# A rotary projection: splitting the rotated heads before the turn instead of behind it

## The diff under test

The split moves ahead of the turn. ScalarE rounds the rotated heads in SBUF to the fp16 high piece, VectorE subtracts it from the rotated heads in SBUF to make the low piece, TensorE turns both pieces in fp16 (eight turns instead of four) into one PSUM bank, and ScalarE copies both turned pieces out in one instruction. The four steps stand 2, 3, 4 and 5 banks behind the matmuls. The ring of rotated heads has four buffers instead of two. The loops of VectorE, ScalarE and TensorE are written out; GpSimd and SyncE keep theirs. The turns at the start of the stage use two banks of the projection.

```diff
+ROTS = 4
+HIGH, LOW, TURN, KEEP = 2, 3, 4, 5
...
-        rot = m.sb("rot", [P, 2, HPB, D1])
+        rot = m.sb("rot", [P, ROTS, HPB, D1])
+        rot_pieces = m.sb("rot_pieces", [P, ROTS, 2, HPB, D1], F16)
+        identh = m.sb("identh", [P, P], F16)
...
-        turned_ps = m.ps("rot_ps", [P, 2, CHUNK])
-        nd = NormedPieces(m, k, turned_ps)
+        turned_ps = m.ps("rot_ps", [P, 2, 2 * CHUNK], F16)
+        nd = NormedPieces(m, k, qkv_ps[:, 0:2, :])
...
-                sp.wait_ge(qk_low, 2 + (c + 1) * NR - (ROT - 1 - r))
+                sp.wait_ge(kept, 2 + (c + 1) * NR - (ROT - 1 - r))
...
+        entries = [(t, n) for t in range(TILES) for n in range(BANKS1)]
+
+        def behind(at, lag):
+
+            if 0 <= at - lag < len(entries) and entries[at - lag][1] < ROT:
+                return entries[at - lag]
+            return None
...
         def _(dve):
...
+            dve.tensor_copy(identh[:, :], k.ident[:, :]).then_inc(ident_made, 1)
...
+            for at in range(len(entries) + TURN):
+                bank = entries[at] if at < len(entries) else None
+                if bank is not None and bank[1] < ROT:
+                    t, n = bank
+                    g = t * ROT + n
+                    dve.wait_ge(done, t * BANKS1 + n + 1)
+                    dve.wait_ge(rot_ready, g + 1)
+                    for tab, out in ((cos, xc), (sin, xs)):
+                        dve.scalar_tensor_tensor(
+                            out=out[:, g % 2, :, :, :].rearrange("p h a w -> p (h a) w"),
+                            in0=qkv_ps[:, n, :].rearrange("p (h a w) -> p (h a) w", h=HPB, a=2),
+                            scalar=1 / W_SCALE, in1=bcast(tab[:, t:t + 1, :], [P, 2 * HPB, D1 // 2]),
+                            op0=ALU.mult, op1=ALU.mult).then_inc(scaled, 1)
+                    dve.wait_ge(scaled, (g + 1) * 2)
+                    dve.sem_inc(freed, 1)
...
-                    if rotated is not None:
-                        j, r = rotated
-                        t, g = i * (2 * PT) + j, j * ROT + r
-                        high, low = (qk[:, j // PT, r * HPB:(r + 1) * HPB, e, j % PT * P:(j % PT + 1) * P]
-                                     for e in range(2))
-                        dve.wait_ge(qk_high, t * ROT + r + 1)
-                        dve.tensor_tensor(low, turned_ps[:, g % 2, :].rearrange("p (h t) -> p h t", h=HPB), high,
-                                          ALU.subtract).then_inc(qk_low, 1)
...
+                if behind(at, LOW):
+                    t, r = behind(at, LOW)
+                    g = t * ROT + r
+                    dve.wait_ge(qk_high, g + 1)
+                    dve.tensor_tensor(rot_pieces[:, g % ROTS, 1, :, :], rot[:, g % ROTS, :, :],
+                                      rot_pieces[:, g % ROTS, 0, :, :], ALU.subtract).then_inc(qk_low, 1)
...
         def _(pool):
...
-                            pool.wait_ge(rot_turned, t * ROT + n + 1)
-                            out = rot[:, g % 2, :, :].rearrange("p h (a w) -> p h a w", a=2)
+                            pool.wait_ge(qk_low, t * ROT + n + 1)
+                            out = rot[:, g % ROTS, :, :].rearrange("p h (a w) -> p h a w", a=2)
...
         def _(act):
...
-                        act.activation(qk[:, j // PT, r * HPB:(r + 1) * HPB, 0, j % PT * P:(j % PT + 1) * P],
-                                       turned_ps[:, g % 2, :].rearrange("p (h t) -> p h t", h=HPB),
-                                       ACT.Copy).then_inc(qk_high, 1)
+            for at in range(len(entries) + KEEP):
+                if behind(at, HIGH):
+                    t, r = behind(at, HIGH)
+                    g = t * ROT + r
+                    act.wait_ge(rot_ready, 2 + g + 1)
+                    act.wait_ge(rot_turned, g + 1)
+                    act.activation(rot_pieces[:, g % ROTS, 0, :, :], rot[:, g % ROTS, :, :], ACT.Copy) \
+                       .then_inc(qk_high, 1)
+                if at < len(entries) and entries[at][1] == ROT:
+                    t, n = entries[at]
+                    act.wait_ge(done, t * BANKS1 + n + 1)
+                    act.wait_ge(v_stored[t % 2], t // 2 * 16 + 16)
+                    act.activation(v[:, t % 2, :, 0:D1], qkv_ps[:, n, :].rearrange("p (g d) -> p g d", g=G1),
+                                   ACT.Copy, scale=1 / W_SCALE).then_inc(v_high, 1)
+                if behind(at, KEEP):
+                    t, r = behind(at, KEEP)
+                    g, b, cols = t * ROT + r, t // PT % 2, slice(t % PT * P, (t % PT + 1) * P)
+                    if r == 0 and t % PT == 0:
+                        act.wait_ge(stored[b], (t // (2 * PT) + 1) * 32 * ROT)
+                    act.wait_ge(rot_turned, ROTS + g + 1)
+                    act.activation(qk[:, b, r * HPB:(r + 1) * HPB, :, cols],
+                                   turned_ps[:, g % 2, :].rearrange("p (e h t) -> p h e t", e=2, h=HPB),
+                                   ACT.Copy).then_inc(kept, 1)
...
         def _(pe):
...
+            pe.wait_ge(ident_made, 1)
+            for at in range(len(entries) + TURN):
+                if at < len(entries):
+                    t, n = entries[at]
+                    pe.wait_ge(freed, at + 1)
+                    for step, (kt, (px, pw)) in enumerate(product(range(KD), PRODUCT)):
+                        ins = pe.matmul(qkv_ps[:, n, :], nd.xT[:, px, kt, t * P:(t + 1) * P],
+                                        w[:, pw, kt, n * CHUNK:(n + 1) * CHUNK], start=(step == 0),
+                                        stop=(step == KD * len(PRODUCT) - 1))
+                    ins.then_inc(done, 1)
+                if behind(at, TURN):
+                    t, r = behind(at, TURN)
+                    g = t * ROT + r
+                    pe.wait_ge(qk_low, ROTS + g + 1)
+                    pe.wait_ge(kept, g + 1)
...
+                    for e in range(2):
                         for h in range(HPB):
-                            ins = pe.transpose(turned_ps[:, g % 2, h * P:(h + 1) * P], rot[:, g % 2, h, :],
-                                               k.ident[:, :])
-                        ins.then_inc(rot_turned, 1)
+                            first = (e * HPB + h) * P
+                            ins = pe.transpose(turned_ps[:, g % 2, first:first + P], rot_pieces[:, g % ROTS, e, h, :],
+                                               identh[:, :])
+                    ins.then_inc(rot_turned, 1)
```

More of the change, by code:

```diff
@@ L1360, in qkv1 @@
         rot_turned = m.sem("rot_turned")
+        ident_made = m.sem("ident_made")
+        kept = m.sem("kept")
         qk_high = m.sem("qk_high")
@@ L1415, in _ @@
             dve.sem_inc(freed, BANKS1)
-            dve.sem_inc(qk_low, 2)
+            dve.sem_inc(qk_low, ROTS)
+            dve.tensor_copy(identh[:, :], k.ident[:, :]).then_inc(ident_made, 1)
             nd.norm(dve)
             dve.wait_ge(loaded, 32)
[L1419 to L1443, removed]
-                    if rotated is not None:
-                        j, r = rotated
-                        t, g = i * (2 * PT) + j, j * ROT + r
-                        high, low = (qk[:, j // PT, r * HPB:(r + 1) * HPB, e, j % PT * P:(j % PT + 1) * P]
-                                     for e in range(2))
-                        dve.wait_ge(qk_high, t * ROT + r + 1)
-                        dve.tensor_tensor(low, turned_ps[:, g % 2, :].rearrange("p (h t) -> p h t", h=HPB), high,
-                                          ALU.subtract).then_inc(qk_low, 1)
@@ new lines, in _ @@
+            for at in range(len(entries) + TURN):
[13 more added lines that the diff above has]
+                    dve.sem_inc(freed, 1)
+                elif bank is not None:
+                    t, n = bank
+                    dve.wait_ge(v_high, t + 1)
+                    dve.scalar_tensor_tensor(out=v[:, t % 2, :, VL:VL + D1],
+                                             in0=qkv_ps[:, n, :].rearrange("p (g d) -> p g d", g=G1),
+                                             scalar=1 / W_SCALE, in1=v[:, t % 2, :, 0:D1], op0=ALU.mult,
+                                             op1=ALU.subtract).then_inc(v_low, 1)
+                    dve.wait_ge(v_low, t + 1)
+                    dve.sem_inc(freed, 1)
+                if behind(at, LOW):
[4 more added lines that the diff above has]
+                                      rot_pieces[:, g % ROTS, 0, :, :], ALU.subtract).then_inc(qk_low, 1)
@@ L1461, in _ @@
                         for n in range(ROT):
-                            g = j * ROT + n
+                            g = (b * PT + j) * ROT + n
                             pool.wait_ge(scaled, (t * ROT + n + 1) * 2)
-                            pool.wait_ge(rot_turned, t * ROT + n + 1)
-                            out = rot[:, g % 2, :, :].rearrange("p h (a w) -> p h a w", a=2)
+                            pool.wait_ge(qk_low, t * ROT + n + 1)
```

(8 more changed lines are left out.)

## What the kernel has to compute

```python
xqkv = x @ Wqkv                                   # 2048 x 256 by 256 x 3072
xq = xqkv[..., :q_size].reshape(B, S, N_HEADS, HEAD_DIM)
xk = xqkv[..., q_size:q_size + kv_size].reshape(B, S, N_KV_HEADS, HEAD_DIM)
xv = xqkv[..., q_size + kv_size:].reshape(B, S, N_KV_HEADS, HEAD_DIM)
# rotary embedding of xq and xk
x1, x2 = (xf[..., :half], xf[..., half:])
real = x1 * cos - x2 * sin
imag = x1 * sin + x2 * cos
...
scores = jnp.einsum('bqhd,bkhd->bhqk', xq, xk) * scale
```

## Where the time went without the edit

| what | before |
| --- | --- |
| time, median of 3 runs (range) | 2153.83 us (2153.35 to 2155.46) |
| time of the profiled execution | 2153.59 us |
| its span | 2151.9 us |
| busy over the whole span: TensorE / VectorE / ScalarE / GpSimd | 1946.0 / 1656.8 / 1150.5 / 1022.6 us |
| first matmul of the stage / last subtraction ends | 802.4 / 989.6 us |
| busy from 900 to 950 us: TensorE / VectorE / ScalarE / GpSimd | 46.12 / 44.32 / 15.18 / 31.87 us |
| granted TensorE clock from 900 to 950 us | 1.00 |

### Profiler output for the unedited kernel

One profiled execution on the slowest core, in us unless ns is written; L12 is line 12 of the kernel. 1 busy time (PEld: TensorE's weight loads), 2 busy tenths in 40 slices (PEclk: granted clock), 3 DMA queues, 4 the chain that ended last, 5 costly groups with the idle time before them and its releaser, 6 DMA issues. The chain is left out here.

```text
span 2151.9 us, 44111 instructions
## 1 busy us (share of the span) xinstructions
PE 1946.0 (90%) x16576; PEld 1194.8 (56%) x16576; DVE 1656.8 (77%) x3616; ACT 1150.5 (53%) x1706; POOL 1022.6 (48%) x919
## 2 busy tenths in 40 slices
PE   4699989998779969995999999999999999988998
PEld 3432223333645544442577777777777777777565
DVE  6589889984665668886999999999999999613565
ACT  3425777786234422332567777777777777700332
POOL 0000120002005416663588888888888888900232
PEclk8669999999869989997999999999999999999899
DMA  1260000000020014455343243234222232261000
GB/s 52 62 127 1 1 1 1 2 2 9 7 98 1 1 20 118 122 151 166 60 124 80 80 119 80 80 80 119 80 80 80 80 80 60 51 251 77 2 20 20
DMA packets 166274, 142.36 MB, mean 66 GB/s; under 512 B 81132, under 2 KB 142460, under 8 KB 160704
## 3 DMA queue, kind: packets, MB, share of 16 engines
q1 hardware_dynamic: 165728, 139.21, 23.3%
q10 hardware_dynamic: 352, 0.53, 0.1%
HBM read 76.09 MB, written 46.56 MB: 57 GB/s over the span
## 5 line engine op out<-in xcount | busy, mean ns | idle before, releaser
L1795 POOL TENSOR_TENSOR attn_low<-attn_prob,attn_high 128x1024 f16<-128x1024 f32 (+2 forms) x448 | 604.1, 1370 | 127.9 <-ACT attn_prob L1909 127.4
L1909 ACT ACTIVATE attn_high<-attn_shift 128x1024 f16<-128x1024 f32 (+2 forms) x448 | 320.3, 715 | 259.1 <-DVE attn_shift L1863 205.9
L1960 PE MATMUL attn_o_ps<-attn_v,attn_high 128*128 128x129 f16 x2176 | 388.0, 219 | 2.1 <-POOL attn_low L1795 2.1
L1961 PE MATMUL attn_o_ps<-attn_v,attn_high 128*128 128x128 f16 x2176 | 388.0, 220 | 0.0
L1962 PE MATMUL attn_o_ps<-attn_v,attn_low 128*128 128x129 f16 x2176 | 386.9, 218 | 0.0
L876 DVE TENSOR_REDUCE attn_part<-attn_ring_ps 128x1 f32<-128x512 f32 (+3 forms) x576 | 341.4, 654 | 46.6 <-PE attn_ring_ps L955 23.6
L942 ACT ACTIVATE attn_prob<-attn_score_ps 128x1024 f32<-128x1024 f32 (+3 forms) x320 | 268.8, 901 | 107.9 <-PE attn_score_ps L1003 106.9
L1863 DVE TENSOR_TENSOR attn_shift<-attn_score_ps,attn_row 128x1024 f32<-128x1024 f32 (+3 forms) x384 | 308.8, 818 | 18.0 <-PE attn_score_ps L1940 17.3
L1909 ACT ACTIVATE attn_prob<-attn_shift 128x1024 f32<-128x1024 f32 (+2 forms) x448 | 315.8, 705 | 0.0
L1823 DVE TENSOR_REDUCE attn_part<-attn_max_ps 128x1 f32<-128x512 f32 x384 | 262.1, 685 | 44.1 <-PE attn_max_ps L1924 40.6
L1197 POOL TENSOR_TENSOR f_hid_pieces<-f_hid,f_hid_pieces 128x512 f16<-128x512 f32 x72 | 83.0, 1155 | 383.1 <-ACT f_hid_pieces L1278 382.6
(11 more groups left out here) (215 smaller groups left out, 3122.2 us busy)
## 6 DMA issues: line engine op xcount, KB each, us to landing
qk_scr<-qkv_qk SPq DMA_DIRECT2D x80, 256.0 KB
attT_scr<-attT SPq DMA_DIRECT2D x64, 256.0 KB, 2.4
attn_row<-row_scr SPq DMA_DIRECT2D x62, 256.0 KB, 3.4
attn_q<-qk_scr SPq DMA_DIRECT2D x15, 1024.0 KB, 5.1
wo_attT<-attT_scr SPq DMA_DIRECT2D x15, 1024.0 KB, 9.8
v_scr<-qkv_v SPq DMA_DIRECT2D x16, 258.0 KB, 3.4
attn_v<-v_scr SPq DMA_DIRECT2D x4, 1032.0 KB, 7.5
row_scr<-attn_mxT SPq DMA_DIRECT2D x248, 0.5 KB
```

What stands on the lines that cost most here:

```text
L1795: ins = pool.tensor_tensor(low[:, u % plan.RING, s, off:CHUNK], prob[:, u % 2, s, off:CHUNK], high[:, u % plan.RING, s, off:CHUNK], ALU.su ...
L1909: ins = act.activation(out, shift[:, u % 2, s, off:CHUNK], ACT.Exp, scale=SCALE)
L1960: pe.matmul(o_ps[:, t, 0:VO], ph, vh, start=start, stop=False, skip_group_check=True)
L1961: pe.matmul(o_ps[:, t, 0:D1], ph, vl, start=False, stop=False, skip_group_check=True)
```

## On the chip

New time over old: 1.0233, so slower.

| | before | after |
| --- | --- | --- |
| median time, 4 runs each (range) | 2154.47 us (2153.35 to 2155.46) | 2206.13 us (2202.26 to 2206.8) |
| ratio, 95% interval | | 1.0233 [1.0218, 1.0248] |
| span of the profiled execution | 2151.9 us | 2200.6 us |
| first matmul of the stage to the first VectorE instruction of the attention | 802.42 to 999.57: 197.2 us | 801.93 to 1048.96: 247.0 us |

The change made the kernel slower by 2.3%. The stage grew by 49.9 us, which is the whole of it: the spans differ by 48.7 us.

What follows compares the result with a forecast made beforehand. The prediction took VectorE to bound the stage and summed 2153.8 + 42 (subtraction waiting for GpSimd) - 6 (waits saved) + 1 (longer drain) = 2191 us, range 2146 to 2225.

Steps and rivals of the forecast that it cites:

- VectorE sets the pace of the stage: From 802 to 989 us VectorE's instructions stand back to back, 2.03 us a rotated bank against TensorE's 1.73 us.
- the collision: VectorE's subtraction, both operands in SBUF, waits for GpSimd's rotation, 0.65 us in four of a tile's five banks: 42 us.
- keep its two instructions together: Alternative case: GpSimd runs its two rotations of a bank unbroken, each subtraction waits 1.37 us, time about 2237 us.
- 6 us of waits: Saved in the stage: 5.7 us for TensorE before the first product and about 2 us for ScalarE, counted as 6.
- The longer drain: At the end of the stage, a longer drain was to lose 1 us.
- eight fp16 turns cost what four fp32 ones did: On TensorE, eight fp16 turns should cost about the same as four fp32 ones, 0.43 us of a bank's 1.73 us.
- ScalarE had room for the larger copy: ScalarE, busy 15 of 50 us, was to have room for a copy of twice the size.

## Looking back

### Why the prediction was right, and where it was off

The prediction was 2191 us, slower; 2206.13 us was measured, 2.3% above the kernel before. The main cause of the loss is the one it named: by splitting ahead of the turn, VectorE's subtraction reads both its operands from SBUF while GpSimd's rotation reads SBUF too, and the second of the two to start is held up by the first: the 62 subtractions that start 0.07 us behind a rotation last 1.20 us, the others 0.69. With one of the subtraction's operands taken from PSUM instead (and the low pieces thereby not computed), the instruction fell from 1088 to 691 ns and the time from 2206.1 to 2174.8 us. With the operands left as they are and only the subtraction started ahead of GpSimd, it fell to 688 ns and the time to 2167.4 us, and GpSimd paid instead: 1027 instead of 724 ns for its first instruction.

- That VectorE sets the pace of the stage held as far as the collision goes: what the subtraction loses there, 31.6 us, is about what the time gave back, 31.3 us, when one operand came from PSUM. It failed for the waits, below.
- The collision was counted as 64 waits of 0.65 us, 42 us. The count was nearly right: a subtraction takes 1.20 us when it meets GpSimd and 0.69 when it doesn't, and the trace has 62 of the long ones among 80. The size was too large: a meeting costs 0.51 us, 31.6 us in all. The whole remainder of GpSimd's instruction was taken as lost, but the end of the subtraction came 0.55 us after GpSimd's, less than its usual 0.69. GpSimd did not keep its two instructions together either, which would have made each wait 1.37 us: the subtraction went between them. The Trainium skill ("SBUF — State Buffer", Who interferes with whom; SBUF: two separate sides) says that a VectorE instruction with two SBUF inputs contends with a GpSimd one that reads SBUF, and that the one that starts first keeps the other out until it has ended. The traces agree: with GpSimd first the subtraction grew to 1.20 us, and with the subtraction first GpSimd's instruction grew to 1.11 us (means of 1088 and 1027 ns).
- The step that failed: 6 us of waits were to fall away, those of the multiplication for TensorE above all. They grew, from 5.7 to 22.4 us. In TensorE's order the turn of a bank stands between two banks' matmuls and needs a low piece that VectorE finished only one step earlier (a step is one bank in each engine's order). From the start of the eight turns it takes 1.95 us until the matmuls behind them have made the next bank (909.11 to 911.06 us in the trace). Where VectorE's step is shorter than that, it waits: 0.81 us behind the one step of a tile that has no subtraction, as the V bank is not rotated, and 0.39 us behind the step of the V bank, whose subtraction is the short one. Each wait comes 15 times, 18.0 us in all; the other 4.4 us stand at the start of the stage, as before the change (4.8). With turn and copy one bank later, and nothing else changed, these waits were 4.3 us and the time fell from 2206.1 to 2189.5 us. The place of the turns thus cost 17 us, and the prediction had these waits down as a small gain. It had not asked how soon behind VectorE's result TensorE uses it.
- The longer drain, the time from the last subtraction to the attention, was taken as 1 us; it was 4.7. VectorE's idle time there went from 10.00 to 14.73 us. ScalarE's last copy ends at 1036.59 us, but the last two stores are issued only at 1039.82, behind eight others whose issue takes 6.31 us. Issuing those eight now begins 1.7 us ahead of the end of the last subtraction and began 6.6 us ahead of it before, for a store now waits for ScalarE's copy and no longer for the subtraction. This was read from the two traces; no run undid it alone.
- That eight fp16 turns cost what four fp32 ones did held: 0.46 against 0.43 us up to the next matmuls. That ScalarE had room for the larger copy held too, as far as the runs show: with the PSUM operand and the later turns together, copy and turns unchanged, the time was 2157.7 us, 1.0005 of the kernel before (interval 0.9992 to 1.0018).

The sum in the end: 31.6 us of collision, 16.7 of waits for TensorE (5.7 to 22.4) and 4.7 of drain make 53.0 us, against 49.9 us by which the stage grew. The multiplication's wait for VectorE's own products fell by 5.4 us (5.6 to 0.2), which leaves 47.6; 2.3 us stay unassigned. That the forecast came within 15 us is partly luck: two errors partly cancelled, 10 us too much for the collision and 26 us too little for the waits and the drain.

### What to carry to other kernels

Before an operand of VectorE moves from PSUM to SBUF, look at what GpSimd does in the same microsecond: here the price was not in the instruction's shape but in the neighbour (0.69 us alone, 1.20 beside GpSimd), and whichever started second paid it, so the order of the issues could hand it to the engine that had time (2206.1 to 2167.4 us). When steps are pipelined by fixed lags, count for each pair of engines how many steps lie between one's result and the other's use of it; here one step was too few, as VectorE's steps differ in length, and turning one step later took 17 us off. In a trace, look for instructions of one shape with two durations (0.69 and 1.20 us here), for this standstill stood in no list of waits.

### What was not expected of the hardware

A held instruction is shown as running. In the changed kernel the subtraction starts in the trace 0.07 us behind GpSimd's first instruction and lasts 1.20 us instead of 0.69; GpSimd's second, which starts 0.62 us behind the subtraction, lasts 1.18 instead of 0.73 us. So both engines paid at each of the 62 meetings, 0.51 and 0.45 us, and the table of busy times makes both look busier (VectorE 1690.3 instead of 1656.8 us, GpSimd 1050.7 instead of 1022.6), though the only work added to them is one copy of the 128 x 128 identity.
